# Second layer's attention: 64- and 32-column products with sums from the exponentials, and a new order of steps

## The edit

The second layer's attended rows are formed as the first layer's are: for each head one product of the high probabilities with high and low values side by side (64 columns), and one of the low probabilities with the high values (32 columns) onto its first half. VectorE adds the halves with a reduction over 512 PSUM elements per graph, GpSimd multiplies both graphs by the reciprocals in one instruction, and the sums come from `accum_out` of ScalarE's exponentials. The negation of the maxima moves from VectorE to ScalarE. The step lists of all engines, and the order and numbers of the banks, are new.

```diff
 attend_1(m, g):    # TensorE
-                        at = hd * (DH + 1)
-                        last = products(ps(f"o1_{g}")[:, at:at + DH + 1],
-                                        [([pT1[:, g, s, hd] for s in range(2)], [v1[:, t, g, hd] for t in range(2)])])
+                        o = ps(f"o1_{g}")[:, hd * 2 * DH:(hd + 1) * 2 * DH]
+                        nc.tensor.matmul(o, pT1[:, g, 0, hd], v1[:, g, hd].rearrange("p s d -> p (s d)"), start=True, stop=False)
+                        last = nc.tensor.matmul(o[:, 0:DH], pT1[:, g, 1, hd], v1[:, g, hd, 0], start=False, stop=True)
...
-                def leaky_max_1(m):
+                def negated_leaky_max_1(m):    # ScalarE
                     act.wait_ge(S["p1_max"], 4 * m + 4)
...
                     nc.scalar.activation(p1_lmax[:], p1_max[:], ACT.Prelu, alpha=ALPHA).then_inc(S["p1_lmax"], 1)
+                    act.wait_ge(S["p1_lmax"], m + 1)
+                    nc.scalar.activation(p1_nmax[:], p1_lmax[:], copy, scale=-1.0).then_inc(S["p1_nmax"], 1)
 exp_1(m, r):    # ScalarE, 16 exponentials a pair
...
+                    if past(m):
+                        act.wait_ge(S["o1_recip"], m)
...
                             last = nc.scalar.activation(p1[:, r, g, c], p1[:, r, g, c], ACT.Exp,
-                                                        bias=p1_nmax[:, r, g, c:c + 1])
+                                                        bias=p1_nmax[:, r, g, c:c + 1],
+                                                        accum_out=p1_sum[:, g, c, r:r + 1])
...
-                def negated_max_1(m):    # VectorE
...
-                    V_.tensor_scalar(p1_nmax[:], p1_lmax[:], -1.0, None, ALU.mult).then_inc(S["p1_nmax"], 1)
...
 recip_1(m):    # VectorE
-                    for g in range(G):
-                        dve.wait_ge(S["o1_ps"], 2 * m + g + 1)
-                        V_.reciprocal(o1_rsum[:, g].unsqueeze(2), rows_and_sum(g)[:, :, DH:DH + 1]).then_inc(S["o1_recip"], 1)
-
-                def attention_scaled_1(m):
...
+                    V_.reciprocal(p1_rsum[:], p1_sum[:]).then_inc(S["o1_recip"], 1)
+
+                def attention_added_1(m, g):
+                    dve.wait_ge(S["o1_ps"], 2 * m + g + 1)
...
+                    V_.tensor_reduce(o1[:, g], ps(f"o1_{g}")[:].rearrange("p (h s d) -> p h d s", s=2, d=DH), AX_X,
+                                     ALU.add).then_inc(S["o1_added"], 1)
...
+                def attention_scaled_1(m):    # GpSimd
+                    pool.wait_ge(S["o1_recip"], m + 1)
+                    pool.wait_ge(S["o1_added"], 2 * m + 2)
+                    heads = o1[:].rearrange("p g (h d) -> p (g h) d", d=DH)
+                    V_.tensor_tensor(heads, heads, p1_rsum[:].rearrange("p g c r -> p (g c r)").unsqueeze(2).broadcast_to(
+                        [P, G * HEADS, DH]), ALU.mult).then_inc(S["o1_scaled"], 1)
```

More of the change, by code:

```diff
@@ L25 @@
 BANKS = 8
-CONSTANTS = 9
+CONSTANTS = 7
 DEPTH = 7
@@ L33 @@
 PE_BANKS = [
[L34 to L62, removed]
+    ("y0", 5, 2, "x1_ready", 1, 1),
+    ("f", 6, 3, "x2_ready", 1, 1),
+    ("q0", 2, 0, "q0_sb", 1, 1),
+    ("w", 5, 5, "out_ready", 1, 1),
+    ("edges", 4, 1, "p0_masked", 4, 4),
+    ("k0", 1, 0, "k0_sb", 1, 1),
+    ("v1", 7, 4, "v1_lo", 1, 1),
+    ("h_0", 0, 2, "h_gelu", 4, 1),
+    ("h_1", 3, 2, "h_gelu", 4, 2),
+    ("h_2", 6, 2, "h_gelu", 4, 3),
+    ("q1", 7, 3, "q1_sb", 1, 1),
+    ("k1", 2, 3, "k1_sb", 1, 1),
+    ("o0_0", 0, 1, "o0_added", 2, 1),
+    ("s1_0", 7, 3, "p1_max", 4, 1),
+    ("s1_1", 2, 3, "p1_max", 4, 2),
+    ("s1_2", 3, 3, "p1_max", 4, 3),
+    ("s1_3", 1, 3, "p1_max", 4, 4),
+    ("o0_1", 4, 1, "o0_added", 2, 2),
+    ("h_3", 6, 2, "h_gelu", 4, 4),
+    ("o1_0", 4, 4, "o1_added", 2, 1),
+    ("o1_1", 0, 4, "o1_added", 2, 2),
+    ("s0_0", 5, 0, "p0_exp", 4, 1),
+    ("s0_1", 7, 0, "p0_exp", 4, 2),
+    ("s0_2", 2, 0, "p0_exp", 4, 3),
+    ("s0_3", 3, 0, "p0_exp", 4, 4),
+    ("v0_0", 6, 0, "v0_lo", 4, 1),
+    ("v0_1", 1, 0, "v0_lo", 4, 2),
+    ("v0_2", 0, 0, "v0_lo", 4, 3),
+    ("v0_3", 4, 0, "v0_lo", 4, 4),
 ]
@@ L74 @@
             "q1_sb", "k1_sb", "v1_hi", "s1_leaky", "p1_exp", "p1_hi", "oT1_hi",
-            "p1_lmax",
+            "p1_lmax", "p1_nmax",
             ],
@@ L179, in build @@
         pT1 = sb("pT1", [G, 2, HEADS, P], F16)
-        o1_rsum = sb("o1_rsum", [G, HEADS])
+        p1_sum, p1_rsum = (sb(n, [G, C, ROWS]) for n in ("p1_sum", "p1_rsum"))
         o1 = sb("o1", [G, D])
@@ L413, in steps @@
                     if live(n - 3):
-                        transpose_attention_0(n - 3)
+                        transpose_probs_0(n - 3, 1)
+                    if live(n - 5):
+                        transpose_x2(n - 5)
+                    if live(n - 6):
+                        transpose_probs_1(n - 6, 0)
+                        transpose_probs_1(n - 6, 1)
                     if live(n - 4):
@@ L418, in steps @@
                         store(n - 7)
+                    if live(n - 3):
+                        transpose_attention_0(n - 3)
                     if live(n - 1):
                         transpose_x(n - 1)
+                    if live(n):
+                        load_x(n)
                     if live(n - 6):
                         transpose_attention_1(n - 6)
-                    if live(n):
-                        load_x(n)
                     if live(n - 2):
                         transpose_probs_0(n - 2, 0)
+                    if live(n - 1):
+                        load_adj0(n - 1)
                     if live(n - 3):
                         transpose_x1(n - 3)
[L429 to L437, removed]
                 rows_from_x(0)
@@ L685, in steps @@
                         feed_forward(n - 3)
+                    if live(n):
+                        queries_keys_0(n, 'q0', wq0)
+                    if live(n - 5):
+                        last_product(n - 5)
+                    if live(n - 1):
+                        transpose_edges(n - 1)
+                    if live(n):
+                        queries_keys_0(n, 'k0', wk0)
                     if live(n - 4):
                         values_1(n - 4)
-                    if live(n - 5):
-                        last_product(n - 5)
-                    if live(n):
-                        queries_keys_0(n, "k0", wk0)
-                        queries_keys_0(n, "q0", wq0)
+                    if live(n - 2):
+                        hidden(n - 2, 0)
+                        hidden(n - 2, 1)
+                        hidden(n - 2, 2)
+                    if live(n - 3):
+                        queries_keys_1(n - 3, 'q1', wq1)
+                        queries_keys_1(n - 3, 'k1', wk1)
+                    if live(n - 1):
+                        attend_0(n - 1, 0)
+                    if live(n - 3):
+                        scores_1(n - 3)
+                    if live(n - 1):
+                        attend_0(n - 1, 1)
+                    if live(n - 2):
+                        hidden(n - 2, 3)
+                    if live(n - 4):
+                        attend_1(n - 4, 0)
+                        attend_1(n - 4, 1)
+                    if live(n):
+                        scores_0(n)
+                        value_biases_0(n, (0, 1))
+                        values_0(n, 0)
+                        value_biases_0(n, (2, 3))
+                        values_0(n, 1)
+                        values_0(n, 2)
+                        values_0(n, 3)
                 pe.wait_ge(s_const, CONSTANTS)
@@ L832, in values_high_1 @@
                     for g in range(G):
-                        last = nc.scalar.activation(v1[:, 0, g, :, 0:DH],
+                        last = nc.scalar.activation(v1[:, g, :, 0],
                                                     ps("v1")[:, g * D:(g + 1) * D].rearrange("p (h d) -> p h d", d=DH), copy)
@@ L856, in steps @@
                 def steps(n):
+                    if live(n - 2):
+                        exp_0(n - 2, 1)
+                        values_high_0(n - 2, 0)
+                        probs_high_0(n - 2, 1)
                     if live(n - 6):
@@ L859, in steps @@
                     if live(n - 2):
+                        exp_0(n - 2, 2)
                         probs_high_0(n - 2, 2)
                         exp_0(n - 2, 3)
-                    if live(n - 5):
-                        leaky_1(n - 5, 2)
-                    if live(n - 2):
+                        values_high_0(n - 2, 1)
                         probs_high_0(n - 2, 3)
@@ L876, in steps @@
                     if live(n - 5):
-                        values_high_1(n - 5)
+                        exp_1(n - 5, 1)
+                        probs_high_1(n - 5, 0)
+                        exp_1(n - 5, 2)
                     if live(n - 4):
@@ L884, in steps @@
                         probs_high_1(n - 5, 2)
-                    if live(n - 1):
-                        queries_keys_out_0(n - 1, "k0", k0, bk_col)
```

(117 more changed lines are left out.)

108 lines of the change are left out of this document (10 added, 98 removed).

## The computation

```python
def _L1_gnn_ref(features, adj, Wq, Wk, Wv, Wffn, g1, b1, g2, b2):
    ...
    q, k, v = heads(features @ Wq), heads(features @ Wk), heads(features @ Wv)
    e = jnp.einsum('whqd,whkd->whqk', q, k)
    e = jnp.where(e >= 0, e, ALPHA * e)
    attn = jax.nn.softmax(jnp.where(adj[:, None] > 0, e, NEG), axis=-1)
    h = jnp.einsum('whqk,whkd->whqd', attn, v)
    h = h.transpose(0, 2, 1, 3).reshape(w, n, H * DH)      # H = 8, DH = 32
    out = _layernorm(h, g1, b1)
    out = jnp.concatenate([out, features], axis=-1) @ Wffn.T
    out = _layernorm(out, g2, b2)
    return out + features
```

## Where the time went without the edit

| | |
|---|---|
| median of 3 runs | 2362.34 us (2361.5 to 2366.05) |
| profiled execution, its own time | 2364.65 us |
| its span | 2362.9 us |
| mean granted TensorE clock | 0.981 of full |
| PE busy | 2257.5 us (96%) |
| PEld busy | 1832.1 us (78%) |
| ACT busy | 2133.4 us (90%) |
| DVE busy | 2062.3 us (87%) |
| POOL busy | 2006.5 us (85%) |

### Profiler output for the unedited kernel

How to read it: one execution, slowest core, us unless ns; L and a number is a source line. 1 busy time by engine, 2 the same in 40 slices (tenths; PEclk the granted TensorE clock), 3 DMA queues, 4 the chain that set the end, 5 groups by cost and what they waited for, 6 DMA issues and landing times.

```text
span 2362.9 us, 82437 instructions
## 1 busy us (share of the span) xinstructions
PE 2257.5 (96%) x30016; PEld 1832.1 (78%) x30016; DVE 2062.3 (87%) x5580; ACT 2133.4 (90%) x6027; POOL 2006.5 (85%) x2133
## 2 busy tenths in 40 slices
PE   4799999999999999999999999999999999999973
PEld 2578888877878878888888887888888888788762
DVE  5679999999999999999999998999999999899963
ACT  4699999999999999999999999999999999999962
POOL 5678888888988988988888888888888888888863
PEclk8899999999999999999999999999999999999996
DMA  6447767676676776767767777677676676776643
GB/s 169 81 83 124 124 120 125 117 128 121 121 126 119 123 129 115 124 124 120 121 121 129 120 122 128 114 124 131 112 126 125 118 122 122 127 123 120 113 82 63
DMA packets 950390, 280.97 MB, mean 119 GB/s; under 512 B 879073, under 2 KB 949473, under 8 KB 949986
## 3 DMA queue, kind: packets, MB, share of 16 engines
q1 hardware_dynamic: 946816, 273.32, 66.4%
q10 hardware_dynamic: 3170, 2.37, 0.3%
HBM read 40.12 MB, written 16.78 MB: 24 GB/s over the span
## 4 chain that ended last, share of the span: by engine, by line
PE 72%; POOL 6%; ACT 5%; DMA 3%; issue 3%; DVE 1%; SPq 1%; ACTq 0%; POOLq 0%; DVEq 0%
PE bank L475 56%; PE bank L576 8%; PE bank L543 5%; ACT p L775 2%; DMA yT<-x_rows 1%; DMA pT<-p1h 1%; PE bank L526 1%; POOL p0h L1222 1%; PE bank L506 1%; POOL x_rows L1222 1%; POOL p1h L1222 1%; POOL o_rows L1222 1%; ACT L775 1%; POOL x2b L1323 1%; POOL edge_rows L1247 1%
## 5 line engine op out<-in xcount | busy, mean ns | idle before, releaser
L989 DVE TENSOR_TENSOR pm<-pT,bank 128x4096 f16<-128x4096 f16 x256 | 570.3, 2269 | 3.3 <-DMA pT<-p0h 3.3
L475 PE MATMUL bank<-wv,xT 128*128 128x512 f16 (+1 forms) x2304 | 460.1, 345 | 0.0
L775 ACT ACTIVATE p<-bank,p_nmax 128x128 f32<-128x128 f32 x1024 | 365.2, 388 | 4.1 <-DVE p_nmax L980 3.4
L475 PE MATMUL bank<-yT,w 128*128 128x256 f16 x3072 | 358.5, 274 | 7.2 <-DMA yT<-x_rows 4.7
L1222 POOL TENSOR_TENSOR p0h<-p,p0h 128x512 f16<-128x512 f32 x256 | 298.5, 1166 | 59.6 <-ACT p0h L848 59.4
L475 PE MATMUL bank<-w,h 128*128 128x256 f16 x3072 | 347.4, 273 | 0.2 <-POOL h L1222 0.2
L475 PEld LDWEIGHTS bank<-wv,xT 128*128 128x128 f16 x2304 | 213.7, 98 | 163.0 <-issue 17.7
L475 PEld LDWEIGHTS bank<-yT,w 128*128 128x128 f16 x3072 | 296.1, 98 | 45.2 <-issue 10.5
L475 PEld LDWEIGHTS bank<-w,h 128*128 128x128 f16 x3072 | 301.4, 98 | 35.9 <-issue 0.3
L1222 POOL TENSOR_TENSOR h<-h_f,h 128x512 f16<-128x512 f32 (+1 forms) x257 | 300.7, 1170 | 25.4 <-ACT h L744 21.5
L762 ACT ACTIVATE p<-p,p_nmax 128x128 f32<-128x128 f32 x1024 | 318.6, 393 | 0.7 <-DVE p_nmax L974 0.7
(11 more groups left out here) (107 smaller groups left out, 5001.2 us busy)
## 6 DMA issues: line engine op xcount, KB each, us to landing
x_sb<-in_x_dram SPq DMA_DIRECT2D x64, 256.0 KB, 3.0
adj_i<-in_adj_dram SPq DMA_DIRECT2D x128, 128.0 KB, 2.7
out_dram<-x2b SPq DMA_DIRECT2D x64, 256.0 KB, 2.6
xT<-x_rows SPq DMA_TRANSPOSE x128, 3.1
pT<-p0h SPq DMA_TRANSPOSE x128, 4.7
oT<-o_rows SPq DMA_TRANSPOSE x128, 3.1
pT<-p1h SPq DMA_TRANSPOSE x128, 5.9
p<-in_L_gnn_W_dram ACTq DMA_DIRECT2D x1, 1024.0 KB, 5.8
```

The lines of the kernel that those rows point to most:

```text
L475: last = nc.tensor.matmul(o, l, r, start=(first and k == 0), stop=(final and k == len(todo) - 1))
L775: last = nc.scalar.activation(p0[r % 2][:, g, c], ps(f"s0_{r}")[:, at:at + P], ACT.Exp, bias=p0_nmax[:, r, g, c:c + 1], accum_out=p0_sum[: ...
L989: V_.tensor_tensor(pm0[g][:, s], pT0[g][:, s].unsqueeze(1).broadcast_to([P, REL, HEADS, P]), edges[:, g].unsqueeze(2).broadcast_to([P, REL ...
```

## Timing with the edit

New time over old: 1.0434, so slower.

The changed kernel takes 2465.24 us (median of 4 runs, 2463.74 to 2468.19) against 2362.26 us for the kernel before: 103 us more, ratio 1.0434, 95% interval 1.0416 to 1.0452. The prediction was 2375 us, 2335 to 2405 us.

A forecast was written before the change was run, and what follows sets the result against it. The prediction took TensorE as the bound before and ScalarE after: 34.7 us of work plus 0.2 us of waits made 34.9 us a pair, 13 us over 64 pairs above the time before, so 2375 us, range 2335 to 2405 us.

The forecast's parts named there:

- the new order was given nothing: All engines' step lists: the new order keeps five periods between a pair's first and last product, so nothing in the sum.
- ScalarE was left only 0.2 us of waiting a pair: ScalarE: some waits were expected to stay beside its work, about 0.2 us a pair.
- 13 us: Whole kernel: the forecast's loss against the time before, from 0.2 us a pair over 64 pairs.
- TensorE's 16 products a pair at 29 ns, 30 us in all: TensorE: loses 16 of 48 products, 0.46 us a pair; about 2333 us were it still the bound.
- ScalarE's work, 34.7 us a pair: ScalarE: 32.9 us before, plus 1.44 us for sixteen accumulator reads and 0.35 us for the negation.
- the estimate of the negation: ScalarE: negating the maxima there, behind a wait for its own Prelu, adds an estimated 0.35 us a pair.
- ScalarE as the bound, at 34.7 us and 0.2 us of waiting a pair: ScalarE: its work exceeds TensorE's new 34.2 us; with the waits a pair takes 34.9 us.
- VectorE and GpSimd, of which neither was to become the bound: VectorE gets slightly less work, GpSimd about 1 us more; at 340.63 and 330.25 us in the stretch, neither bounds.
- The other side of the range: Rival: nearly all ScalarE's waits go, SBUF reads cost less, TensorE bounds, about 2338 us; faster by over 0.2%: chance 0.31.

## Review

### Why the prediction was wrong

**The outcome and its cause.** The kernel became 103 us slower (2362.3 to 2465.2 us). The forecast of 2375 us had the direction and missed the size. The steps that failed are the two that priced everything but work: the new order was given nothing, and ScalarE was left only 0.2 us of waiting a pair. The new order alone, with the old arithmetic, took 2413.3 us, 49 us above before; the new arithmetic alone, in the old order, 2410.7 us, 47 us above, where the forecast had 13 us. The two halves are equal within the noise. The forecast left out the one and had about a quarter of the other.

**What the new order does.** Every engine repeats a fixed list, and each pair's work leaves one list for another, so a dependency can close a loop from one turn to the next. In the new order several such loops are of nearly the same length, and all run through ScalarE's turn, through some or all of its exponentials of the second layer, and back to the wait of 1.2 us in which ScalarE stands still until VectorE has made the first maximum of the first layer's scores. One turn in the changed kernel, by the timeline of all engines (start, length; in order of time, the first rows end the turn before):

```profile
1004.26 0.72 POOL L1272 TENSOR_TENSOR ln_mean<-ln_mean,columns 128x2 f32<-128x2 f32 x1
1005.11 0.88 DVE L1071 SCALAR_TENSOR_TENSOR x2b<-bank,ln_mean,x2b 128x256 f32<-128x256 f32 x2 [0.49 <-POOL ln_mean L1272]
1009.63 1.17 PE L542 MATMUL bank<-k,q 32*128 32x128 f32 x32 [0.20 <-issue]
1009.94 1.28 DVE L1111 TENSOR_REDUCE o<-bank 128x256 f32<-128x512 f32 x2
1011.14 1.28 DVE L972 TENSOR_REDUCE p_nmax<-bank 128x4 f32<-128x512 f32 x2
1011.92 1.28 ACT L776 ACT_TABLE_LOAD   x1 [1.20 <-DVE p_nmax L972]
...
1027.29 1.24 SPq L348 DMA_TRANSPOSE yT<-x_rows  x1
1032.00 4.09 PE L474 MATMUL bank<-yT,w 128*128 128x256 f16 x36 [1.12 <-DMA yT<-x_rows]
...
1033.74 0.63 ACT L806 ACTIVATE p1h<-p 128x512 f16<-128x512 f32 x1
1034.27 0.64 ACT L834 ACTIVATE v<-bank 128x256 f16<-128x256 f32 x2
1034.44 1.16 POOL L1206 TENSOR_TENSOR p1h<-p,p1h 128x512 f16<-128x512 f32 x1 [0.37 <-ACT p1h L806]
1034.94 0.76 DVE L945 TENSOR_TENSOR v<-bank,v 128x256 f16<-128x256 f32 x2 [0.33 <-ACT v L834]
1035.93 1.47 PE L474 MATMUL bank<-xT,wq 128*128 128x256 f16 x12
```

The loop that closes last leaves out TensorE. ScalarE works from 1011.92 without a stop until its last high part of the second layer's probabilities ends at 1034.37 (22.45 us). GpSimd makes the low part of it, then the edge types, the residual bias and the last reciprocal root, whose end in the turn before was 1004.98 (6.95 us). VectorE waits for that root at 1005.11 and then has no gap up to the first maximum at 1011.14, ahead of which its list has the output rows, the second layer's maxima and its halves (L1111); ScalarE goes on at 1011.92 (6.94 us). The sum is 36.34 us, and 30 of the 42 turns between 503.9 and 2034.7 us last 36.32 to 36.36 us. The scores themselves were ready at 1010.80, 0.34 us before VectorE came to them.

Two roads over TensorE end just behind it. By the first, the first layer's normed rows are transposed (1027.29) and land as TensorE begins the hidden products (the first part of the feed-forward) at 1032.00, 1.12 us late. By the second, the second layer's values (`v1`) and queries (`q1`) share bank 7, and `q1` has to wait until VectorE has taken the low parts of the values at 1035.70; ScalarE gives their high parts only at 1034.27, after all exponentials of the second layer. TensorE starts `q1` at 1035.93, so both end within a quarter of a microsecond of each other, and the next scores are ready 11.1 us later. In the kernel before the values' high parts came ahead of the last quarter of these exponentials, `q1` had another bank than `v1`, and ScalarE waited for the maxima 0.5 us in 1500 us; in the changed kernel it is 49.5 us, and with the new order alone 46.4 us.

**What shows it, and what does not.** That the loop over GpSimd closes is shown by moving one step: with the last reciprocal root ahead of the edge types and the residual bias, VectorE's wait for it went and the changed kernel took 2453.7 us, 11.6 us less. That this was all it gave shows how close the other roads are. With the sixteen accumulator reads taken out of the changed kernel (the sums taken as one) ScalarE's work fell from 34.7 to 33.6 us a pair, the time only by 24.5 us to 2440.7, and ScalarE's idle time rose from 1.7 to 2.4 us. With the transpose made sooner (the root of the last normalisation, the adjacency's load and the normed rows moved) TensorE's wait for it fell from 25.4 to 4.7 us in 1500, its wait for the values' low parts ahead of `q1` rose from 9.2 to 39.6, and the time did not fall: 2460.1 us. That the roads are of nearly one length is read from these runs and from the timeline. The shared bank matters only together with the new arithmetic: with the new order alone TensorE never waits for the values' low parts, but 20.6 us of 1500 for the transpose of the normed rows and 11.9 us for that of the second layer's rows. A kernel with `q1` in another bank, or with all roads shortened, was not tried, so how the 49 us divide among them is not shown. A kernel with the early root and the sooner rows in which the first maximum also went ahead of the second layer's halves came to 2510.1 us: in the turn looked at the maximum then followed the scores by 0.06 us, but the halves came later, and ScalarE got a second wait, of 1.0 us a pair, for the second layer's normed rows. Moving a step that another chain needs does not open the loop.

**TensorE's 16 products a pair at 29 ns, 30 us in all.** Their spacing was right by the timeline; in the time they were worth nothing. The 32 products start within 0.86 us (1008.40 to 1009.26), 28 ns apart; the 48 of the old arithmetic take 1.30 us in the same order. Yet TensorE was busy for 34.8 us a pair before and for 34.9 us after, where the forecast had 34.2 us (what filled the difference was not looked into), and its time without work rose from 0.1 to 1.5 us a pair.

**ScalarE's work, 34.7 us a pair.** Measured 34.7 us, though the estimate of the negation was a little high: a read behind an exponential in SBUF moves the next exponential from 0.29 to 0.38 us, the 0.09 us that was taken from the PSUM exponentials; the negation cost about 0.26 us, not 0.35. The timeline of ScalarE in the changed kernel:

```profile
1014.60 0.22 ACT L751 ACTIVATE p_lmax<-p_max 128x16 f32<-128x16 f32 x1
1014.85 0.21 ACT L753 ACTIVATE p_nmax<-p_lmax 128x16 f32<-128x16 f32 x1
1014.97 0.61 ACT L849 ACTIVATE p0h<-p 128x512 f16<-128x512 f32 x1
...
1023.31 0.43 ACT L762 ACTIVATE p<-p,p_nmax 128x128 f32<-128x128 f32 x1
1023.60 0.23 ACT L762 ACTIVATION_READ_ACCUMULATOR p<-p,p_nmax 128x1 f32 x1
1023.69 0.42 ACT L762 ACTIVATE p<-p,p_nmax 128x128 f32<-128x128 f32 x1
```

**ScalarE as the bound, at 34.7 us and 0.2 us of waiting a pair.** Here the sum went wrong. ScalarE had 1.8 us of idle time a pair before, and the forecast let new work fill it. Some of that idle time was waiting for other engines and did not go: with the new arithmetic in the old order ScalarE still idled for 1.1 us, in the changed kernel 1.7 us. The Trainium skill (Perfetto Trace Analysis, Identifying the Most-Contended Engine) advises to find the engine with the highest occupancy and optimize it first, and (Optimization Strategy) to find the gaps on it and what ends them. This case agrees with the second more than with the first: ScalarE was busy for 1428 of 1500 us, and taking the sixteen reads from it, 73 us of its work in all, returned 24.5 us.

**VectorE and GpSimd, of which neither was to become the bound.** Their work went as forecast, VectorE from 32.0 to 31.1 us and GpSimd from 31.1 to 32.1 us a pair, and neither is full. But both stand in the loop that sets the pace. Of the 47 us of the arithmetic alone, the reads are about 24 (in the old order the time without them is 2386.4 us), and about 24 stay with no cause shown. With the scaling given to VectorE instead of GpSimd that kernel took 2419.4 us, 9 us more; this moves the scaling's time and does not take it away, so it tells only that VectorE is the worse place. The second layer's chain is longer by a step (halves, then scaling, then statistics), and a wait of ScalarE for its normed rows, 18 us in 1500, is new in the kernel with the new arithmetic alone; whether this is the rest was not tried.

**The other side of the range.** The forecast named a way to 2338 us, in which the new order takes ScalarE's waits away and TensorE stays the bound. The new order did take away most of the three waits of before (68 us of 1500, in the changed kernel 4 us), but it put the one for the maxima, 49.5 us, in their place, and TensorE got waits of its own. The upper end of 2405 us left no room for an order that is worse by itself; the direction came out right by the arithmetic alone, though not at the 13 us that it was given.

### What to carry to other kernels

When four engines are each busy for 80 to 95% of the time and every one keeps a fixed order, the sum of an engine's work is only a lower bound of the pace; a new order has to be costed as a loop, from one engine's step through the others back to the same step a turn later. Time a new order and new arithmetic apart before putting them together: here they cost 49 and 47 us alone and 103 us together. Before a step is moved to shorten a loop, look for every other road that ends within a few tenths of a microsecond of it, in all engines' lists, and for what else needs the step that is pushed back.

### What the runs showed of the hardware

The same two normalisations of VectorE (128x256 float32 each, SBUF to SBUF) took 0.74 us together in the changed kernel, where GpSimd stood idle, and 2.40 us in the kernel in which the first maximum had been moved ahead of the second layer's halves, where GpSimd's subtractions of 1.16 and 1.20 us ran beside them; each then lasted about as long as one instruction of GpSimd. In the changed kernel, with GpSimd's next instruction behind them:

```profile
1014.80 0.74 DVE L1051 TENSOR_SCALAR o<-o,ln_mean 128x256 f32<-128x256 f32 x2
1015.66 1.16 POOL L1206 TENSOR_TENSOR p0h<-p,p0h 128x512 f16<-128x512 f32 x1 [0.90 <-ACT p0h L849]
```

The Trainium skill (SBUF — State Buffer, Who interferes with whom) says that VectorE's tensor_scalar in a two-port mode and GpSimd share one pair of ports under an exclusive lock, held for the whole instruction. The 1.2 us each beside instructions of 1.16 and 1.20 us agree with that; whether these instructions ran in such a mode no run here shows.
